# Moving masks, clips, weight rounding and a convolution to other engines in a fused attention, state-space and FFN kernel

## The diff under test

- The 8 clips of sequence 0 go from VectorE to GpSimd, which clips for both sequences now.
- The masks of the 8 pairs of sequence 1 go from VectorE to GpSimd: ScalarE copies the whole 768 columns of scores (before, 256 of them), and GpSimd sets what is above the diagonal to zero in SBUF, in two instructions for a pair.
- The last three of the nine steps of weight rounding go from VectorE to GpSimd, each in two halves.
- The convolution goes into the input projection: GpSimd multiplies the weight by each of the four taps, and TensorE sums four shifted products in PSUM. One ScalarE and three VectorE instructions for each of two channel blocks drop out, in both sequences.
- The projections of two pairs use 32 rows each of TensorE, on different rows, where each used 128 rows with zeros in omega. omega has 2 x 128 columns in place of 8 x 128. The pairs are grouped anew, and the products with v are issued by two pairs.
- Feature and score buffers go from 2 and 3 to 4 and 4; the features overwrite the squares.
- In the second FFN ScalarE computes SiLU in one instruction, in place of a tanh and a VectorE product with the gate.
- The lists of all engines are put in a new order.

```diff
-SLOT_BUFFERS = 2
-S_BUFFERS = 3
+
+H_SCALE = (0.5, 1.0)
+SLOT_BUFFERS = 4
+S_BUFFERS = 4
...
+POOL_MASKS = (8, 9, 10, 11, 12, 13, 14, 15)
...
-    return (4 * (pair // 2) + pair % 2, 4 * (pair // 2) + pair % 2 + 2)
+    first = 8 * (pair // 4) + 4 * (pair % 2) + pair // 2 % 2
+    return (first, first + 2)
+
+
+def rows_of(pair):
+    first = 32 * (2 * (pair // 4) + pair % 2)
+    return slice(first, first + 32)
...
-        omega = sb("omega", [P, PAIRS, P])
+        omega = sb("omega", [P, 2, P])
...
-        feat = sb("feat", [P, SLOT_BUFFERS, 2 * SEQ])
+        feat = sqf
...
+            load(wtap[:], conv_w_t.partition_broadcast(P))
...
+            def taps(first):
+
+                pool.wait_ge(loaded, 16 * LOADS)
+                for tap in (first, first + 1):
+                    pool.tensor_tensor(wtap[:, tap], wtap[:, tap], wxp[:], ALU.mult
+                                       ).then_inc(taps_done, 1)
+
+            def round_weights(n, part):
+
+                half = (6 * P + HID) // 2
+                cols = slice(half * part, half * (part + 1))
+                wq, wr = wnat[:, cols], wround[:, cols]
+                if n == 0:
+                    pool.wait_ge(derived, DERIVED)
+                    pool.tensor_tensor(wq, wq, wr, ALU.add).then_inc(rounded[part], 1)
+                elif n == 1:
+                    pool.wait_ge(rounded[part], 1)
+                    pool.tensor_tensor(wq, wq, wr, ALU.subtract).then_inc(rounded[part], 1)
+                elif n == 2:
+                    pool.wait_ge(rounded[part], 2)
+                    scales = wscale[:, half // FP4_BLOCK * part:half // FP4_BLOCK * (part + 1), 0]
+                    pool.tensor_tensor(blocks(wq), blocks(wq), across(scales, half // FP4_BLOCK),
+                                       ALU.mult).then_inc(rounded[part], 1)
+
             def clip(b, j):
                 n = PAIRS * b + j
                 pool.wait_ge(exp_done.sem, n + 1)
-                if n:
-
-                    pool.wait_ge(clipped.sem, n)
                 pool.tensor_scalar(expf[:, n % SLOT_BUFFERS], expf[:, n % SLOT_BUFFERS], EXP_HIGH,
                                    EXP_LOW, ALU.min, ALU.max).then_inc(clipped.sem, 1)
+
+            def mask(b, j):
+
+                n = PAIRS * b + j
+                pool.wait_ge(s_cross_done.sem, n + 1)
+                for h in range(2):
+                    d = s_sb[:, n % S_BUFFERS, h].rearrange("p (k t) -> p k t", t=P)[:, 0:3:2]
+                    last = pool.affine_select(out=d, in_=d, compare_op=ALU.is_ge, fill=0.0,
+                                              base=0, pattern=[[0, TILES], [1, P]],
+                                              channel_multiplier=-1)
+                last.then_inc(s_pool_done, 1)
 
...
             deviation_a(0)
             deviation_a(1)
+            residual_plus_bias(0)
             constants_of_features()
+            clip(0, 0)
+            clip(0, 1)
+            clip(0, 2)
+            round_weights(0, 1)
+            clip(0, 3)
+            clip(0, 4)
+            round_weights(0, 0)
+            clip(0, 5)
+            clip(0, 6)
+            round_weights(1, 1)
+            round_weights(1, 0)
+            round_weights(2, 1)
+            round_weights(2, 0)
+            clip(0, 7)
             clip(1, 0)
+            taps(0)
             clip(1, 1)
+            taps(2)
             clip(1, 2)
             clip(1, 3)
-            residual_plus_bias(0)
+            mask(1, 0)
             clip(1, 4)
+            clip(1, 5)
             deviation_f(0, 0)
-            residual_plus_bias(1)
-            clip(1, 5)
+            mask(1, 1)
+            mask(1, 2)
+            mask(1, 3)
             clip(1, 6)
             clip(1, 7)
+            mask(1, 4)
+            mask(1, 5)
+            residual_plus_bias(1)
+            mask(1, 6)
...
+                    act.wait_ge(s_ps.sem, n + 1 - SLOT_BUFFERS)
                 act.activation(expf[:, n % SLOT_BUFFERS], bank[:, PROJ_BANKS[n % 2]], ACT.Exp,
...
                 n = PAIRS * b + j
+                whole = n in POOL_MASKS
                 act.wait_ge(s_ps.sem, n + 1)
-                act.wait_ge(s_diag_done.sem, n + 1)
+                if not whole:
+                    act.wait_ge(s_diag_done.sem, n + 1 - masked_by_pool(n + 1))
                 if n >= S_BUFFERS:
                     act.wait_ge(ctx_ps.sem, n + 1 - S_BUFFERS)
-                act.activation(s_sb[:, n % S_BUFFERS, :, P:SEQ],
-                               bank[:, SCORE_BANK:SCORE_BANK + 2, P:SEQ],
+                first, end = (0, SEQ + P) if whole else (P, SEQ)
+                act.activation(s_sb[:, n % S_BUFFERS, :, first:end],
+                               bank[:, SCORE_BANK:SCORE_BANK + 2, first:end],
                                ACT.Copy).then_inc(s_cross_done.sem, 1)
...
+            def ffn_silu(b, t):
+
+                f = ffn[b]
+                act.wait_ge(f.gates_ps.sem, f.gates_ps.at(1, t + 1))
+                act.activation(f.h[:, t], bank[:, f.gate_bank[1] + t, 0:HID], ACT.Silu
+                               ).then_inc(f.silu_done.sem, 1)
...
-            def last_tap(b):
-                for c in range(DT):
-                    act.wait_ge(xp_ps.sem, xp_ps.at(b, c + 1))
-                    act.activation(conv[:, b, c], bank[:, FIRST_BANK[b] + 2 + c, 0:SEQ], ACT.Identity,
-                               scale=convw[:, c, TAPS - 1:TAPS]).then_inc(
-                                       tapped_done.sem, 1)
-
             def silu_in(b, c):
                 if b == 0 and c == 0:
                     act.wait_ge(scaled, 4)
-                act.wait_ge(conv_steps.sem, conv_steps.at(b, (TAPS - 1) * (c + 1)))
-                act.activation(tanh_x[:, b, c], conv[:, b, c], ACT.Tanh, scale=0.5,
+                act.wait_ge(xp_ps.sem, xp_ps.at(b, c + 1))
+                x = bank[:, FIRST_BANK[b] + 2 + c, 0:SEQ]
+                act.activation(tanh_x[:, b, c], x, ACT.Tanh, scale=0.5,
                                bias=convb[:, c:c + 1]).then_inc(tanh_x_done.sem, 1)
-                act.activation(half_x[:, b, c], conv[:, b, c], ACT.Identity, scale=0.5,
+                act.activation(half_x[:, b, c], x, ACT.Identity, scale=0.5,
...
-                elif n == 6:
-                    dve.tensor_tensor(wq, wq, wround, ALU.add).then_inc(derived, 1)
-                elif n == 7:
-                    dve.tensor_tensor(wq, wq, wround, ALU.subtract).then_inc(derived, 1)
-                elif n == 8:
-                    dve.tensor_tensor(blocks(wq), blocks(wq), across(scale, nb), ALU.mult
-                                      ).then_inc(derived, 1)
 
             def scale_weights():
...
-            def clip(b, j):
-                n = PAIRS * b + j
-                dve.wait_ge(exp_done.sem, n + 1)
-                if n:
-                    dve.wait_ge(clipped.sem, n)
-                dve.tensor_scalar(expf[:, n % SLOT_BUFFERS], expf[:, n % SLOT_BUFFERS], EXP_LOW,
-                                  EXP_HIGH, ALU.max, ALU.min).then_inc(clipped.sem, 1)
-
...
-            def convolve(b, c):
-
-                x = bank[:, FIRST_BANK[b] + 2 + c, 0:SEQ]
-                dve.wait_ge(tapped_done.sem, tapped_done.at(b, c + 1))
-                for delay in range(1, TAPS):
-                    tap = TAPS - 1 - delay
-                    if delay > 1:
-                        dve.wait_ge(conv_steps.sem, conv_steps.at(b, (TAPS - 1) * c + delay - 1))
-                    dve.scalar_tensor_tensor(
-                        conv[:, b, c, delay:], x[:, 0:SEQ - delay], convw[:, c, tap:tap + 1],
-                        conv[:, b, c, delay:], ALU.mult, ALU.add).then_inc(conv_steps.sem, 1)
 
             def make_u(b, c):
...
-            def project(b, j):
-                n = PAIRS * b + j
+            def project(b, q):
+
                 pe.wait_ge(znt_done.sem, znt_done.at(b, 1))
-                if n == 0:
+                if b or q:
+                    pe.wait_ge(sq_done.sem, PAIRS * b + 2 * q)
+                else:
                     pe.wait_ge(attention_loaded, 16 * ATTENTION_LOADS)
-                if n >= 2:
-
-                    pe.wait_ge(sq_done.sem, n - 1)
-                pe.matmul(bank[:, PROJ_BANKS[n % 2]], omega[:, j], znt[:, b], start=True, stop=True
-                          ).then_inc(proj_ps.sem, 1)
+                for j in (2 * q, 2 * q + 1):
+                    pe.matmul(bank[:, PROJ_BANKS[j % 2]], omega[rows_of(j), j // 2 % 2], znt[rows_of(j), b],
+                              start=True, stop=True).then_inc(proj_ps.sem, 1)
 
...
-            def context(b, j):
-
-                n = PAIRS * b + j
-                if j == 0:
+            def context(b, q):
+
+                if q == 0:
                     pe.wait_ge(v_done.sem, v_done.at(b, TILES))
                     if b:
                         pe.wait_ge(att_done.sem, att_done.at(b, 0))
-                pe.wait_ge(s_diag_done.sem, n + 1)
```

(141 more changed lines are left out.)

250 lines of the change are left out of this document (111 added, 139 removed).

## The computation

```python
# attention: features of the normalised q and k of 16 heads of 8 columns
proj = einsum('bhtd,rhdm->rbhtm', z / norm(z), omega)       # 2 nodes, 32 features
prf  = exp(clip(proj * sqrt_2s - s, -20, 20)) / sqrt(32)
feat = proj**2 / sqrt(32) * prf * sqw
out  = causal linear attention of feat(q), feat(k), v; then @ w_out.T + b_out
# mixer: state-space scan over the tokens, 16 states of 256 channels
xp, z = split(xn @ in_proj_w.T)
xc    = silu(causal depthwise convolution of xp, 4 taps, + conv_b)
h     = exp(dt * A)[t] * h + (dt * xc)[t] * B[t];  y = sum(h * C[t]) + xc * D
# then y * silu(z), out_proj, gelu and a gated linear unit
# FFN: both inputs of each product are rounded to FP4 in blocks of 16, with one scale each
h = silu(fp4(x) @ fp4(w_gate).T) * (fp4(x) @ fp4(w_up).T);  out = fp4(h) @ fp4(w_down).T
```

## The kernel as it stood

| what | before |
|---|---|
| median of 3 runs | 207.89 us (207.18 to 208.03) |
| the profiled execution, its time | 208.47 us |
| the profiled execution, span of its slowest core (core 2) | 206.7 us |
| spans of the other cores | 201.9 to 205.3 us |
| mean granted TensorE clock, core 2 | 0.851 of full speed |
| TensorE matmuls busy | 151.9 us, 73% |
| VectorE busy | 164.8 us, 80% |
| ScalarE busy | 105.8 us, 51% |
| GpSimd busy | 74.9 us, 36% |

### One profiled run, no edit

How to read it: one execution, slowest core, us unless ns; L and a number is a source line. 1 busy time by engine, 2 the same in 40 slices (tenths; PEclk the granted TensorE clock), 3 DMA queues, 4 the chain that set the end, 5 groups by cost and what they waited for, 6 DMA issues and landing times. The chain is left out here.

```text
span 206.7 us, 2238 instructions; the slowest of 8 cores (201.9 to 206.7 us)
## 1 busy us (share of the span) xinstructions
PE 151.9 (73%) x589; PEld 79.0 (38%) x589; DVE 164.8 (80%) x323; ACT 105.8 (51%) x233; POOL 74.9 (36%) x106
## 2 busy tenths in 40 slices
PE   5999889999979653595358596909649866656764
PEld 2345344455545433452234242303115233323454
DVE  2479999886777956399899999979999974689970
ACT  2133767648485133559873848955254823233233
POOL 3600000011742075100686955618477832200700
PEclk9999999999999999679557998785996996585855
DMA  5660000000000000003898000889100000000001
GB/s 114 196 128 0 0 2 3 0 2 0 3 0 0 0 5 2 0 0 52 136 333 298 3 0 6 113 310 344 47 0 0 0 0 0 0 0 0 2 3 51
DMA packets 7678, 11.11 MB, mean 54 GB/s; under 512 B 2537, under 2 KB 5490, under 8 KB 7666
## 3 DMA queue, kind: packets, MB, share of 16 engines
q1 hardware_dynamic: 7122, 10.71, 19.3%
q10 hardware_dynamic: 544, 0.26, 0.5%
HBM read 10.64 MB, written 0.33 MB: 53 GB/s over the span
## 5 line engine op out<-in xcount | busy, mean ns | idle before, releaser
L1731 PE MATMUL bank<-read,ident 128*128 128x512 f32 x64 | 38.6, 728 | 14.7 <-POOL read L543 14.3
L543 POOL TENSOR_TENSOR read<-state,c_row 128x512 f32<-128x512 f32 x32 | 40.1, 1271 | 20.3 <-DVE state L1293 17.5
L1293 DVE TENSOR_TENSOR_SCAN state<-bank,drive 128x512 f32<-128x512 f32 x32 | 37.9, 1209 | 0.5 <-ACT bank L834 0.2
L834 ACT ACTIVATE bank<-conv,neg_a 128x255 f32<-128x255 f32 x64 | 27.6, 466 | 18.5 <-DVE state L1293 17.1
L1731 PEld LDWEIGHTS bank<-read,ident 128*128 128x128 f32 x64 | 13.2, 228 | 35.1 <-POOL read L543 25.0
L1282 DVE TENSOR_TENSOR drive<-bank,b_row 128x512 f32<-128x512 f32 x32 | 20.7, 673 | 1.9 <-DMA b_row<-b_and_c_rows 1.9
L532 POOL TENSOR_SCALAR expf<-expf 128x512 f32<-128x512 f32 x8 | 5.7, 716 | 42.9 <-DVE expf L1107 32.0
L1578 PE MATMUL bank<-znt,omega 128*128 128x512 f32 x32 | 16.7, 623 | 0.9 <-ACT sqf L681 0.9
L553 POOL TENSOR_SCALAR ffn_rounded<-ffn_magic 128x352 f32<-128x352 bf16 x3 | 3.7, 1240 | 36.1 <-ACT ffn_magic L731 36.1
L1127 DVE TENSOR_TENSOR s_sb<-bank,causal 128x512 f32<-128x512 f32 x16 | 11.0, 687 | 4.5 <-PE bank L1597 4.4
L679 ACT ACTIVATE expf<-bank,minus_s,root2s 128x512 f32<-128x512 f32 x16 | 12.4, 776 | 3.3 <-DVE feat L1117 1.7
(11 more groups left out here) (189 smaller groups left out, 278.8 us busy)
## 6 DMA issues: line engine op xcount, KB each, us to landing
b_row<-b_and_c_rows SPq DMA_DIRECT2D x8, 512.0 KB, 10.9
c_row<-b_and_c_rows SPq DMA_DIRECT2D x8, 512.0 KB, 10.7
omega<-omega_t_dram SPq DMA_DIRECT2D x1, 512.0 KB, 5.6
xa<-x_dram ACTq DMA_DIRECT2D x2, 128.0 KB, 3.2
out_dram<-x SPq DMA_DIRECT2D x2, 128.0 KB, 1.8
wqkv<-w_qkv_t_dram SPq DMA_DIRECT2D x1, 192.0 KB
b_row<-w_down_dram SPq DMA_DIRECT2D x1, 176.0 KB, 4.8
b_row<-w_gate_dram SPq DMA_DIRECT2D x1, 128.0 KB, 4.2
```

Of the source, the lines that this page charges most:

```text
L543: pool.tensor_tensor(read[:, m % READ_BUFFERS], state[:, m % STATE_BUFFERS], c_row[:, s].unsqueeze(1).broadcast_to([P, DT, SEQ]), ALU.mult ...
L834: last = act.activation(decay(m)[:, c, 1:], dt[:, b, c, 1:], ACT.Exp, scale=neg_a[:, c, s:s + 1])
L1293: dve.tensor_tensor_scan(state[:, m % STATE_BUFFERS].rearrange("p c t -> p (c t)"), bank[:, FIRST_BANK[b] + m % DECAYS], drive[:, m % DRIV ...
L1731: pe.matmul(bank[:, FIRST_BANK[b] + 3], ident[:], read[:, m % READ_BUFFERS].rearrange("p c t -> p (c t)"), start=(s == 0), stop=(s == STAT ...
```

## Measured

Change in run time: +3.0%.

The changed kernel is slower. Its median is 215.01 us (213.92 to 215.89), beside 207.96 us (207.18 to 208.53) of the kernel before; the ratio is 1.030, with a 95% interval of 1.023 to 1.037. The profiled execution took 215.17 us, and its slowest core, core 5, has a span of 213.4 us; the others have 205.6 to 211.5 us.

The account below looks back on a forecast made before the run. TensorE and VectorE were taken to bound attention, VectorE alone the scan. The sum was 208 - 8 (attention) - 2.8 (scan) - 1.2 (second FFN) = 196 us, with a range of 190 to 203 us.

Parts of the forecast that it names:

- Attention: 8 us to go: In attention, TensorE and VectorE, both nearly full, lose 8 to 13 us of work, so 8 us of time should go.
- The projections would take half the time at no price: In attention, TensorE's projections, 16.7 us, should take about half if pairs run side by side on different rows.
- GpSimd takes on 25 us as free: In attention, GpSimd's added work, an estimated 25 us against 60 us in which it is mostly idle, costs no time.
- some 20 us: Work VectorE was to lose over the kernel: clips, masks, rounding, convolution and second-FFN gate products; 12.8 us of it in attention.
- the strongest way to the other side: In attention, rounding on GpSimd delays sequence 0's last clip; kernel ends at about 212 us; slower by over 0.5%: chance 0.05.
- The convolution on TensorE costs about nothing: Ahead of the scan, six extra products of a sequence cost about what the VectorE steps cost, so no gain is counted.
- The scan: 2.8 us to go: In the scan, 2.8 us of convolution come off a full VectorE and all of it counts as time gained.
- The second FFN with the mixer's end: 1.2 us: In the second FFN, dropping four gate products of about 2 us from VectorE was counted as 1.2 us gained.

## Review

### Why the prediction was wrong

The forecast was 196 us, as 208 less 8 in attention, 2.8 in the scan and 1.2 in the second FFN. Measured were 215.0 us.

- **Attention: 8 us to go. This term of the sum failed.** The end of attention of both sequences came 5.25 us later as the median of the cores (79.4 against 74.15 us). The reasoning was that VectorE and TensorE were both full there and both got less to do. The busy time did go (VectorE 9.32 to 4.96 of 10 us at 30 to 40 us), but the time did not, for the reasons that follow.
- **The projections would take half the time at no price: this is the step that failed in it, and the main cause of the loss.** With the projections on 32 of TensorE's rows the clock granted at 20 to 50 us fell from 1.00 to 0.66 of full speed, and the projections took 11.9 us in sum in place of 16.7 us, not half. With the 32-row projections and their new pairs of heads as the only edit to the old kernel, the clock fell to 0.64 and the kernel became 3.5% slower (2.5 to 4.5%), about as much as by the whole change (3.0%), with TensorE busy for 10.00 of 10 us at a clock of 0.53. With 128-row projections as the only edit to the changed kernel, the clock came back to 0.94 and the ratio to the old kernel fell from 1.030 to 1.017. That is the largest gain of any single edit to it, but less than half of the loss, and in three further pairs of kernels 128 rows gained 0.6, 1.0 and 0.6 points. Other TensorE instructions of the stretch pay for it: score products take 1.23 us in place of 0.70 us, and scores, mask and copy of one pair must end before the scores of the next pair, as they share two banks, so this is added for each pair in turn.
- **GpSimd takes on 25 us as free: the size held, that it is free is not borne out.** GpSimd's busy time rose from 74.9 to 100.0 us, but VectorE's fell by 13.3 us only (164.8 to 151.5 us), where I had some 20 us: a feature product takes 958 ns in place of 745 ns, 3.6 us more in sum, and those that start beside GpSimd's rounding take 1.16 to 1.28 us. I had named four rounding halves ahead of the last clip as the strongest way to the other side. A milder and earlier form of it is in the traces: rounding on GpSimd waits for VectorE, and a clip waits behind it. Clips and rounding back on VectorE alone changed nothing (1.029). With 128-row projections, the old order of the first 20 us and the first features early the kernel was still 1.015 times the old one, and with clips, rounding and VectorE's whole list for sequence 0 as in the old kernel besides, 1.0005 (0.9975 to 1.0035). But only 0.6 us of this last gain had shown by the end of sequence 0, so its cause stays open. The gains do not add: each edit undone alone gives at most 1.3 points, and all together the 3.
- **The order of the start was not looked at.** A bias sum that waits for the last load stands on GpSimd ahead of the constants, and the scaling of sequence 1 on VectorE ahead of the first feature product. The first exponential came 2.5 us later and the first feature product 2.0 us later. The old order of the first 20 us, put back alone, bought nothing (1.033), but in it the first feature product came later still (24.65 us in place of 23.6 us); the first features ahead of rounding and of sequence 1 besides gave 1.2 points with 32-row projections and 0.75 with 128-row ones, neither clear of the noise by itself.
- **The convolution on TensorE costs about nothing: held.** On core 5 after, from the layer-normed input to the first u:

```profile
91.57 0.57 ACT L848 ACTIVATE xnt_b<-bank,lnb,lng 128x256 f32<-128x256 f32 x1 [0.39 <-PE bank L1551]
...
92.49 5.04 PE L1732 MATMUL bank<-xnt_b,wtap 128*128 128x256 f32 x16
...
96.78 0.43 DVE L1300 SCALAR_TENSOR_TENSOR u<-tanh_x,half_x 128x256 f32<-128x256 f32 x1 [5.40 <-ACT half_x L867]
```

and in the kernel before, core 2:

```profile
85.46 0.56 ACT L762 ACTIVATE xnt_b<-bank,lnb,lng 128x256 f32<-128x256 f32 x1 [0.78 <-PE bank L1526]
...
87.84 2.94 DVE L1241 SCALAR_TENSOR_TENSOR conv<-bank,convw,conv 128x255 f32<-128x255 f32 x6 [2.61 <-ACT conv L777]
...
91.18 0.42 DVE L1248 SCALAR_TENSOR_TENSOR u<-tanh_x,half_x 128x256 f32<-128x256 f32 x1
```

From the end of the copy to the first u it is 4.6 us after (92.14 to 96.78 us) and 5.2 us before (86.02 to 91.18 us), with twelve TensorE instructions more (sixteen, 5.04 us in all) and six VectorE steps and two of ScalarE fewer. The stage from the layer norm to the first scan grew by 0.55 us.
- **The scan: 2.8 us to go, measured 1.9 us. The second FFN with the mixer's end: 1.2 us, measured 2.35 us.** Both signs held. That the sum did too (4.0 against 4.25 us) is luck: one gain came at two thirds of its forecast, the other at about twice. No run isolates either.
- **Not foreseen:** 2.15 us more between the end of attention and the mixer's layer norm of sequence 0. It does not come from the clock: with 32-row projections as the only edit to the old kernel this stretch did not grow (8.3 against 8.2 us), and with everything named above put back it is still 10.1 us. What causes it is not known.

When all of the above is put back, sequence 0 still ends 3.75 us later than in the old kernel. By the traces 2.75 us of that arise at the third pair of heads: its scores come at 30.8 us in place of 28.05 us, and in TensorE's new list the projections of the next two pairs now stand ahead of them. No run tested this. The first scan then starts 4.6 us late, and as the kernel is as fast as before, the gains behind it cancel that.

### What to carry to other kernels

Before products are cut to fewer contraction rows, read the granted clock of the stretch and count what else runs in it: here the saving from 1.97 to 1.13 us for each double projection was lost again with the scores at half speed, and a TensorE that reads as 100% busy was near half clock. When work goes from a full engine to an idle one in a list that runs in order, ask of each moved entry what it waits for and who stands behind it; busy sums do not show it. And when several things change at once, undo them together as well as one by one: here no single edit undone gave half of the loss back, and four together gave all of it.

### What the runs showed of the hardware

- The granted clock does not follow TensorE's busy time alone: 10.00 of 10 us busy at a clock of 0.53 with 32-row projections among the products, 9.99 of 10 us at 1.00 with 128-row ones. Nor do 32-row projections lower it everywhere: in the same execution as the 0.53 it was 1.00 at 50 to 60 us, with 9.06 of 10 us busy and 2.63 us of them on such projections.
- Two 32-row products on distinct rows do run at once: two pairs, of two instructions each, in 1.13 us at the full clock, against 1.97 us on 128 rows.
- A feature product with two SBUF inputs took 1.26 us beside a GpSimd product and 0.74 us without; clips on GpSimd took 0.61 us, and up to 1.30 us beside VectorE (one that ran at 23.15 us on core 5 of the changed kernel).
- In the second FFN the SiLU of ScalarE brought one load of a function table, 1.28 us, at 186.9 us, where the kernel before has one at 202 us; the stage from the last scan to the end still became 2.35 us shorter.
